# Layer-norm statistics moved from VectorE to ScalarE in a two-layer model

## The diff under test

ScalarE computes mean and variance of the norms 1, 2 and 3 in two passes of four 128x128 activations each: the first writes a copy scaled by -1/D whose sum over the row is minus the mean, the second squares the deviation from it and sums. The norm after the mixer (0) stays with VectorE's statistics. GpSimd divides the sum of squares by D as it adds epsilon, and no longer negates the mean. VectorE keeps the scaling of the feed-forward output, now at 22 in place of 24. ScalarE's statistics stand at 0, at 21 and at 24; GpSimd's scales for the norm before the feed-forward part move from 21 to 22, its addition of the output from 25 to 27. The copies go to buffers that are free at that time.

```diff
@@ -141,7 +141,8 @@
     st = sb("ln_stats", [P, 4, TJ, 6])
     mv = sb("ln_mean_var", [P, 4, TJ, 2])
     rs = sb("ln_rstd", [P, 4, TJ])
-    nm = sb("ln_minus_mean", [P, 2, TJ])
+    nm = sb("ln_minus_mean", [P, 4, TJ])
+    dev = sb("ln_square_dev", [P, 4, TJ])
     nb = sb("ln_bias", [P, 2, TJ])
     rx = sb("ln_rstd_x", [P, 2, TJ])
     bx = sb("ln_bias_x", [P, 2, TJ])
@@ -197,8 +198,8 @@
     mo_var = signal("gpsimd", "mo_var", 4, 4)
     mo_added = signal("gpsimd", "mo_added", 1, 1)
 
-    a_stats = signal("vector", "a_stats", 2)
-    a_var = signal("gpsimd", "a_var", 8)
+    a_stats = signal("scalar", "a_stats", 2)
+    a_var = signal("gpsimd", "a_var", 7)
     a_rstd = signal("gpsimd", "a_rstd")
     a_norm = signal("scalar", "a_norm")
     h_norm = signal("scalar", "h_norm")
@@ -229,8 +230,8 @@
     du_here = [signal("sync", f"du_here{k}", 32 * NBLK // 2) for k in range(2)]
     c_here = [signal("sync", f"c_here{k}", 16 * NG0 // CL) for k in range(CL)]
 
-    f_stats = signal("vector", "f_stats", 2, 2)
-    f_var = signal("gpsimd", "f_var", 3, 3)
+    f_stats = signal("scalar", "f_stats", 2, 2)
+    f_var = signal("gpsimd", "f_var", 2, 2)
     f_rstd = signal("gpsimd", "f_rstd", 1, 1)
     f_norm = signal("scalar", "f_norm", 1, 1)
     f_turned = signal("tensor", "f_turned", 1, 1)
@@ -248,7 +249,7 @@
     g2_gelu = signal("scalar", "g2_gelu", 1, 2)
     f3_ready = signal("tensor", "f3_ready", 1, 2)
     f3_read = signal("vector", "f3_read", 1, 2)
-    fo_stats = signal("vector", "fo_stats", 2, 4)
+    fo_stats = signal("scalar", "fo_stats", 2, 4)
     fo_var = signal("gpsimd", "fo_var", 4, 8)
     fo_added = signal("gpsimd", "fo_added", 1, 2)
 
@@ -603,6 +604,36 @@
                                             scale=scale[:, j:j + 1])
             return last
 
+        def stats(s, at, src, over, done):
+
+            for j in range(TJ):
+                last = nc.scalar.activation(over(j), src(j), ACT.Copy, scale=-1.0 / D,
+                                            accum_out=nm[:, at, j:j + 1])
+            last.then_inc(done.sem, 1)
+            act.wait_ge(done.sem, done.at(s, 1))
+            hold(act)
+            for j in range(TJ):
+                last = nc.scalar.activation(over(j), src(j), ACT.Square, bias=nm[:, at, j:j + 1],
+                                            accum_out=dev[:, at, j:j + 1])
+            last.then_inc(done.sem, 1)
+
+        def a_stat(s):
+            act.wait_ge(a_rstd.sem, a_rstd.at(s - 1))
+            hold(act)
+            stats(s, 1, lambda j: Xj(s, j), lambda j: rn[:, j, :], a_stats)
+
+        def f_stat(s):
+            act.wait_ge(mo_added.sem, mo_added.at(s))
+            hold(act)
+            act.wait_ge(f_rstd.sem, f_rstd.at(s - 1))
+            hold(act)
+            stats(s, 2, lambda j: Xj(s, j), lambda j: fx[:, j, :], f_stats)
+
+        def f_out_stats(s):
+            act.wait_ge(f3_read.sem, f3_read.at(s))
+            hold(act)
+            stats(s, 3, lambda j: fo[:, j, :], lambda j: fr[:, 0, j * D:(j + 1) * D], fo_stats)
+
         def a_normalize(s):
             act.wait_ge(a_rstd.sem, a_rstd.at(s))
             hold(act)
@@ -703,6 +734,8 @@
             if m == 0:
 
                 act.wait_ge(used.sem, used.at(used_step))
+                if ready is f1_ready:
+                    act.wait_ge(fo_stats.sem, fo_stats.at(s - 1))
             nc.scalar.activation(fr[:, m, :], p_f[:, :], ACT.Copy,
                                  scale=W(scale)[:, m:m + 1]).then_inc(read.sem, 1)
 
@@ -711,6 +744,8 @@
             nc.scalar.activation(to[:, :, :], fr[:, :, :], func).then_inc(done.sem, 1)
 
         def prepare(s, b, at):
+            if at == 0:
+                a_stat(s)
             if at == 3:
                 a_normalize(s)
             if at == 6:
@@ -732,6 +767,8 @@
                 read_uz(s, b, NH + (at - 43) // 2)
 
         def feed(s, at):
+            if at == 21:
+                f_stat(s)
             if at == 23:
                 f_normalize(s)
             if at == 26:
@@ -748,6 +785,8 @@
         def feed_end(s, at):
             if at in (6, 9, 12, 15):
                 f_read(g2_ready, g2_read, "h2_s", g1_gelu, s, s, (at - 6) // 3)
+            if at == 24:
+                f_out_stats(s)
             if at == 15:
                 f_activate(s, g2_read, g2_gelu, fg, ACT.Gelu)
 
@@ -826,10 +865,6 @@
             dve.wait_ge(mo_read.sem, mo_read.at(s))
             stats(s, 0, lambda j: mo[:, j, :], mo_stats)
 
-        def a_stat(s):
-            dve.wait_ge(a_rstd.sem, a_rstd.at(s - 1))
-            stats(s, 1, lambda j: Xj(s, j), a_stats)
-
         def softplus_mask(s, b):
 
             dve.wait_ge(sp_ln.sem, sp_ln.at(s))
@@ -854,11 +889,6 @@
             nc.vector.tensor_tensor_scan(flat(pair(hs, j)), flat(pair(dA, j)), flat(p_dr[:, :, :]), 0.0,
                                          ALU.mult, ALU.add).then_inc(scanned.sem, 1)
 
-        def f_stat(s):
-            dve.wait_ge(mo_added.sem, mo_added.at(s))
-            dve.wait_ge(f_rstd.sem, f_rstd.at(s - 1))
-            stats(s, 2, lambda j: Xj(s, j), f_stats)
-
         def f_gate(s, m):
 
             dve.wait_ge(f2_ready.sem, f2_ready.at(s, m + 1))
@@ -869,30 +899,24 @@
                                            scalar=W("w2_s")[:, m:m + 1], in1=fr[:, m, :],
                                            op0=ALU.mult, op1=ALU.mult).then_inc(f_gated.sem, 1)
 
-        def f_out_stats(s):
+        def f_out_scale(s):
             dve.wait_ge(f3_ready.sem, f3_ready.at(s))
             dve.wait_ge(fo_added.sem, fo_added.at(s - 1))
             nc.vector.tensor_tensor(fo[:, :, :], p_f[:, :].rearrange("p (j d) -> p j d", j=TJ),
                                     W("w3_s").rearrange("p (a d) -> p a d", a=1).broadcast_to([P, TJ, D]),
                                     ALU.mult).then_inc(f3_read.sem, 1)
-            dve.wait_ge(f3_read.sem, f3_read.at(s))
-            stats(s, 3, lambda j: fo[:, j, :], fo_stats)
 
         def prepare(s, b, at):
-            if at == 0:
-                a_stat(s)
             if at == 39:
                 softplus_mask(s, b)
 
         def feed(s, at):
-            if at == 21:
-                f_stat(s)
             if at in (41, 44, 47, 50):
                 f_gate(s, (at - 41) // 3)
 
         def feed_end(s, at):
-            if at == 24:
-                f_out_stats(s)
+            if at == 22:
+                f_out_scale(s)
 
         def mix_end(s, b, at):
             if at == 7:
@@ -935,27 +959,29 @@
 
             pool.wait_ge(stats.sem, stats.at(s))
             hold(pool)
-            nc.gpsimd.tensor_scalar(to, mv[:, at, :, 1], LN_EPS, None, ALU.add).then_inc(var.sem, 1)
+            if at == 0:
+                nc.gpsimd.tensor_scalar(to, mv[:, at, :, 1], LN_EPS, None, ALU.add).then_inc(var.sem, 1)
+            else:
+                nc.gpsimd.tensor_scalar(to, dev[:, at, :], 1.0 / D, LN_EPS, ALU.mult, ALU.add).then_inc(var.sem, 1)
             pool.wait_ge(var.sem, var.at(s, 1))
             nc.gpsimd.tensor_tensor(to, to, half_neg[:, :], ALU.pow).then_inc(var.sem, 1)
 
         def a_scales(s, b):
 
 
-            r, v = rx[:, b, :], mv[:, 1, :, 1]
+            r, v = rx[:, b, :], dev[:, 1, :]
             pool.wait_ge(a_norm.sem, a_norm.at(s - 1))
             pool.wait_ge(h_norm.sem, h_norm.at(s - 2))
             rstd(s, 1, a_stats, a_var, r)
-            nc.gpsimd.tensor_scalar(nm[:, 0, :], mv[:, 1, :, 0], -1.0, None, ALU.mult).then_inc(a_var.sem, 1)
-            pool.wait_ge(a_var.sem, a_var.at(s, 3))
+            pool.wait_ge(a_var.sem, a_var.at(s, 2))
             nc.gpsimd.tensor_tensor(tmp[:, :], r, r, ALU.mult).then_inc(a_var.sem, 1)
-            nc.gpsimd.tensor_tensor(bx[:, b, :], nm[:, 0, :], r, ALU.mult).then_inc(a_var.sem, 1)
+            nc.gpsimd.tensor_tensor(bx[:, b, :], nm[:, 1, :], r, ALU.mult).then_inc(a_var.sem, 1)
+            pool.wait_ge(a_var.sem, a_var.at(s, 4))
+            nc.gpsimd.tensor_tensor(tmp[:, :], tmp[:, :], v, ALU.mult).then_inc(a_var.sem, 1)
             pool.wait_ge(a_var.sem, a_var.at(s, 5))
-            nc.gpsimd.tensor_tensor(tmp[:, :], tmp[:, :], v, ALU.mult).then_inc(a_var.sem, 1)
+            hold(pool)
+            nc.gpsimd.tensor_scalar(tmp[:, :], tmp[:, :], 1.0 / D, RMS_EPS, ALU.mult, ALU.add).then_inc(a_var.sem, 1)
             pool.wait_ge(a_var.sem, a_var.at(s, 6))
-            hold(pool)
-            nc.gpsimd.tensor_scalar(tmp[:, :], tmp[:, :], RMS_EPS, None, ALU.add).then_inc(a_var.sem, 1)
-            pool.wait_ge(a_var.sem, a_var.at(s, 7))
             nc.gpsimd.tensor_tensor(tmp[:, :], tmp[:, :], half_neg[:, :], ALU.pow).then_inc(a_var.sem, 1)
             pool.wait_ge(a_var.sem, a_var.at(s))
             nc.gpsimd.tensor_tensor(s2[:, :], tmp[:, :], r, ALU.mult)
@@ -1018,8 +1044,12 @@
 
         def normalize(s, t, at, var):
             pool.wait_ge(var.sem, var.at(s, 2))
```

(15 more changed lines are left out.)

## The computation

```python
def _L0_attn_ref(x, norm_w, ...):                 # after a layernorm of x
    xn = x * rsqrt(mean(x * x) + 1e-6) * norm_w
    u, z = split(xn @ in_proj_w.T)                 # 256 + 256
    u = silu(causal_conv(u, conv_w, conv_b))       # 4 taps
    dt, Bm, Cm = split(u @ x_proj_w.T)             # 8, 32, 32
    dt = softplus(dt @ dt_proj_w.T + dt_proj_b)
    # per position: h = exp(dt*A) * h + dt*B*u ;  y = sum_n h*C     (256 x 32 states)
    y = (scan(...) + u * D) * silu(z)
    return x + y @ out_proj_w.T

def _L0_ffn_ref(x, ...):                           # after a layernorm of x
    h = silu(lin1(x)) * lin2(x)                    # 128 -> 512
    h = gelu(h1(h)); h = gelu(h2(h))               # 512 -> 512, twice
    return lin3(h)                                 # 512 -> 128

x = x + _layernorm(_L0_attn_ref(_layernorm(x), ...))
x = x + _layernorm(_L0_ffn_ref(_layernorm(x), ...))
# then the second layer: attention and mixture of experts, in the same form
```

## Where the time went without the edit

| | |
|---|---|
| time, median of 3 runs | 4355.18 us |
| profiled execution, its own time | 4354.97 us |
| its span | 4353.2 us |
| TensorE matmul busy | 3686.2 us (85%) |
| VectorE busy | 3496.3 us (80%) |
| ScalarE busy | 2353.1 us (54%) |
| GpSimd busy | 2101.7 us (48%) |
| the same in 1060 to 1220 us (first layer), of 160 us | TensorE 132.12, VectorE 141.08, ScalarE 97.56, GpSimd 122.54 |
| granted TensorE clock in that stretch | 0.88 |

### Profiler output for the unedited kernel

How to read it: one execution, slowest core, us unless ns; L and a number is a source line. 1 busy time by engine, 2 the same in 40 slices (tenths; PEclk the granted TensorE clock), 3 DMA queues, 4 the chain that set the end, 5 groups by cost and what they waited for, 6 DMA issues and landing times. The chain is left out here.

```text
span 4353.2 us, 52924 instructions
## 1 busy us (share of the span) xinstructions
PE 3686.2 (85%) x12710; PEld 1304.4 (30%) x12710; DVE 3496.3 (80%) x5399; ACT 2353.1 (54%) x3591; POOL 2101.7 (48%) x1358
## 2 busy tenths in 40 slices
PE   3888878888788887888886699999999969999999
PEld 0222222222222222222222133333333324444444
DVE  2998999989999899998981588788888857667766
ACT  2665566755666556665662166666666623333333
POOL 2877788777887788877881122122222210000000
PEclk7898888988889888998898599899989879999999
DMA  3111111111111111111110211111111100000000
GB/s 116 56 48 64 64 56 43 49 62 65 55 42 51 61 65 54 42 53 59 65 54 32 81 58 42 49 59 44 46 59 54 41 23 6 5 5 5 5 8 8
DMA packets 104363, 201.81 MB, mean 46 GB/s; under 512 B 7406, under 2 KB 30846, under 8 KB 103710
## 3 DMA queue, kind: packets, MB, share of 16 engines
q1 hardware_dynamic: 104094, 199.47, 13.3%
HBM read 161.22 MB, written 37.29 MB: 46 GB/s over the span
## 5 line engine op out<-in xcount | busy, mean ns | idle before, releaser
L1009 POOL TENSOR_TENSOR state<-state,c_rep 128x1024 f32<-128x1024 f32 x512 | 1203.4, 2359 | 414.6 <-DVE state L854 388.2
L854 DVE TENSOR_TENSOR_SCAN state<-decay,p_drive 128x1024 f32<-128x1024 f32 x512 | 1170.7, 2287 | 57.2 <-DVE p_drive L846 17.2
L1692 DVE TENSOR_REDUCE row_max<-p_scores 128x1 f32<-128x512 f32 x1088 | 685.5, 679 | 160.2 <-PE p_scores L1438 158.4
L1586 ACT ACTIVATE probs_T<-p_scores_T 128x512 f32<-128x512 f32 x1024 | 563.6, 597 | 342.6 <-PE p_scores_T L1456 337.9
L687 ACT ACTIVATE decay<-dt_rep,a_neg 128x511 f32<-128x511 f32 x1030 | 672.6, 711 | 111.1 <-DVE state L854 102.9
L846 DVE TENSOR_TENSOR p_drive<-dtu_rep,p_b 128x1024 f32<-128x1024 f32 x512 | 627.0, 1225 | 91.4 <-DMA dtu_rep<-dt_scratch 29.3
L450 PE MATMUL p_y<-state,w 128*32 128x512 f32 x2064 | 618.3, 682 | 0.0
L439 PE MATMUL p_b<-b_parts,pick_b 128*128 128x512 bf16 x514 | 218.5, 426 | 341.0 <-DVE p_drive L846 339.8
L1438 PE MATMUL p_scores<-k_stack,q_stack 72*128 72x512 bf16 x1088 | 454.4, 430 | 31.2 <-DMA q_stack<-q_k_scratch 20.3
L1456 PE MATMUL p_scores_T<-q_stack,k_stack 75*128 75x512 bf16 x1024 | 413.1, 413 | 56.3 <-DMA q_stack<-minus_max_parts 44.7
L706 ACT ACTIVATE ffn_raw<-p_ffn,w 128x512 f32<-128x512 f32 x208 | 142.4, 685 | 500.5 <-PE p_ffn L510 250.5
(11 more groups left out here) (231 smaller groups left out, 4794.2 us busy)
## 6 DMA issues: line engine op xcount, KB each, us to landing
c_rep<-c_scratch SPq DMA_DIRECT2D x136, 256.0 KB
dt_rep<-dt_scratch SPq DMA_DIRECT2D x132, 256.0 KB
dtu_rep<-dt_scratch SPq DMA_DIRECT2D x132, 256.0 KB
k_stack<-q_k_scratch SPq DMA_DIRECT2D x216, 96.0 KB
q_stack<-q_k_scratch SPq DMA_DIRECT2D x216, 96.0 KB
dt_scratch<-dt_dtu SPq DMA_DIRECT2D x34, 512.0 KB, 5.4
q_k_scratch<-q_k_parts SPq DMA_DIRECT2D x36, 384.0 KB, 2.8
w<-w_in SPq DMA_DIRECT2D x1, 4456.0 KB, 14.4
```

The costliest lines, as they stand in the source:

```text
L854: nc.vector.tensor_tensor_scan(flat(pair(hs, j)), flat(pair(dA, j)), flat(p_dr[:, :, :]), 0.0, ALU.mult, ALU.add).then_inc(scanned.sem, 1)
L1009: nc.gpsimd.tensor_tensor(pair(hs, j), pair(hs, j), crep[:, j % NG0, :].unsqueeze(1).broadcast_to([P, 2, T]), ALU.mult)\
L1586: nc.scalar.activation(pt[:, i % RP, :], p_st[i % 2][:, :], ACT.Exp).then_inc(exped.sem, 1)
L1692: nc.vector.tensor_reduce(mx[:, j, h:h + 1], p_s[i % 3][:, :], AX.X, ALU.max).then_inc(maxed.sem, 1)
```

## A guess before measuring

VectorE was taken to set the first layer's pace. Losses of 2 us (first norm) and 0.8 us (others) per sample, 45 us, plus 5 us for the last sample's chain, gave 4405 us, range 4330 to 4475.

## On the chip

Change in run time: +1.6%.

The changed kernel took 4424.8 us (median of 4 runs, 4417.73 to 4435.63) against 4355.6 us, a ratio of 1.0162 with a 95% interval of 1.0134 to 1.0190: 69 us slower.

What follows compares the result with a forecast made beforehand.

Steps and rivals of the forecast that it cites:

- Who sets the pace: First layer: VectorE's product-and-scan pairs set the pace; taking three norms' statistics off it is worth 70 us if nothing interferes.
- Price of the statistics on ScalarE: ScalarE: eight 128x128 activations take 3.3 us; with summed outputs and the wait between passes, 4 to 5 us per norm.
- Norm before the mixer: First norm: later statistics and scales slip TensorE's transpose and VectorE's read; some 2 us lost per sample, not 1.3 gained.
- Later scales ahead of the feed-forward normalization: Before the feed-forward part: later GpSimd scales delay ScalarE's normalization by about 3 us.
- the output norm's cost on ScalarE: Between ScalarE's feed-forward normalization and the decay: output norm's statistics add 4 to 5 us, against 6 us of slack.
- Decays late: VectorE's scans: decays arrive late after 7 to 8 us of delay; VectorE ends the stretch 1 to 3 us later.
- The sum: Whole kernel: about 2.8 us more per sample, 45 us, plus 5 us for the last sample's uncovered chain.
- The rival that I named: Summed activations cost little, slack holds them, two thirds of VectorE's saving survives: near 4310 us; faster by over 0.3%: 0.21.

## Looking back

### Why the prediction was right in sum, and which steps failed

**The largest part of the 69 us comes from GpSimd's place in the change, not from ScalarE's work.** The scales of the norm before the feed-forward part stand one pair of states later in GpSimd's list. That move alone, with every statistic left on VectorE, took 4420.7 us against 4350.7 us of the kernel before (ratio 1.0166, 1.0142 to 1.0190). Taken out of the full change, it left 4379.3 us, 29 us above before instead of 69 (ratio 1.0083, 1.0063 to 1.0103). The second part is the output norm on ScalarE, 3 us of work ahead of the activation of u. With that norm also left on VectorE, at its old place, the kernel took 4364.4 us, 14 us above before. The shares depend on the order: with the output norm alone moved and the scales in place the kernel lost 51 us (4405.6 us). The full change with only the output norm taken out was not run.

**Who sets the pace.** I took VectorE as the pace of the first layer and its relief as worth 70 us if nothing got in the way. Its busy time did fall by 77 us, 19 of them in a softplus mask that the change does not touch. But GpSimd's run from the softplus exponential to VectorE's gating was packed before as well, with 0.09 us between the end of the product before it and its start, and the gating had almost no wait (1.5 us in all). So there was next to no room for the exponential to come later. In the change it comes 5.8 us later, and the lateness is passed on (waits in 15 samples of the changed kernel, total us, times, longest):

```profile
POOL dt_dtu L995 <- ACT layer_out L699: 69.3, 15, 4.7
PE p_pre L432 <- ACT z L669: 63.1, 15, 4.2
DVE ffn_gated L898 <- PE p_ffn L493: 57.2, 15, 3.8
```

VectorE waited 166 us more for TensorE in three waits: for this gating, for the second read of y and for the spread of B. The saving was eaten whole. That the chain and not the amount of ScalarE's work does this is borne out by one more kernel: with the norms before the mixer and before the feed-forward part on ScalarE, 6 us more work per sample, and the exponential where it was, the kernel lost only 14 us, and its gating waited 55.2 us for TensorE.

**Price of the statistics on ScalarE: put too high.** I put 4 to 5 us on a norm; it took 2.95 us. The first-pass activations took 0.29 us each, those with a bias from memory 0.39, and reading the sum out 0.19, overlapped with the next. The Trainium skill ("ScalarE: Activation LUTs", What ACT_TABLE_LOAD costs) gives 186 ns plus 0.833 ns per column for an activation with constant scale and bias, and 93 ns more for each operand that is a column in memory; by that 128 columns take 293 and 386 ns, an estimate that this trace agrees with (295 and 390 ns on average).

**Norm before the mixer: wrong.** I forecast 2 us lost per sample, because its later scales would hold up TensorE's transpose and with it VectorE's read of y. With only this norm moved the kernel took 4347.6 us (ratio 0.9990, 0.9972 to 1.0009), and VectorE waited 41.7 us for y in all, against 43.7 before. The first layer was 25 us shorter, 1.7 us per sample; not all of that need be the change's, as the granted clock in it was 0.91 against 0.89. What holds the transpose is not the normalization alone: TensorE runs eight matmuls of the feed-forward part just before it, 4.62 us in the kernel before:

```profile
1061.09 4.62 PE L510 MATMUL p_ffn<-ffn_gated,w 128*128 128x512 f32 x8
1065.55 0.60 PE L386 MATMUL p_pre<-w,rms_normed 128*128 128x128 f32 x4
```

The changed kernel still ended them after its normalization was done, so the delay had room:

```profile
1092.45 4.67 PE L511 MATMUL p_ffn<-ffn_gated,w 128*128 128x512 f32 x8
1096.95 0.60 PE L387 MATMUL p_pre<-w,rms_normed 128*128 128x128 f32 x4
```

There the normalization had ended at 1095.7. In the kernel before it was done at 1061.5 and the transpose came at 1065.6: a slack of 4 us that could be read, where I took the transpose as tied to the normalization.

**Later scales ahead of the feed-forward normalization: right, and under-weighted.** I said that they delay it by about 3 us: 2.9 us with the move alone, 1.7 us in the full change, where VectorE's scans come earlier. I carried this as one of two parts beside the output norm's cost on ScalarE, and summed both to 0.8 us per sample. Putting the scales back took 40 of the 69 us away.

**Decays late: the wrong path.** I expected VectorE to wait for decays, the exponentials that its scans use. Its waits for them were 4.0 us in all before and 4.4 after; the lead of three pairs held. What came late was u, for which TensorE stands still in front of the next spread of B (87.0 us in all; VectorE then waits 73.5 us for the spread, against no wait before), and the exponential, for which GpSimd stands still.

**The sum: 50 us forecast, 69 measured.** Two errors partly cancelled: a loss at the mixer's norm that did not exist (2 us per sample), and a loss behind the feed-forward norm put at 0.8 us per sample, where the first layer alone grew by 78 us in 15 samples, 5.2 us each. That the time fell near the forecast is in part luck. The rival that I named, most of VectorE's saving kept near 4310 us, was met by no kernel: the fastest, with only the norm before the mixer moved, took 4347.6 us.

**What stays open.** The loss grows with the lateness of the exponential, but not in proportion: with the scales alone later, 3.0 us of it cost 3.6 us per sample; in the full change 5.8 us cost 5.2. Nor do the parts add up. The output norm alone lengthened the first layer by 65 us; together with the other two, scales at their old place, by 31 us. The later scales cost 70 us alone, but the kernel with the later scales and that norm's statistics on ScalarE lost only 20 us (ratio 1.0057, 1.0034 to 1.0080). I didn't separate why. The granted clock is not the cause of the loss (0.88 in the changed kernel's first layer, 0.89 before; in the kernel with ScalarE's activation of z later in its list it was 0.87, and the first layer 25 us shorter than in the change), but it moves small differences.

### What to carry to other kernels

When work moves between engines in lists that run in order, the small instructions that follow it move too: look at what stands in front of each of them on its own engine. Four-column scales placed behind one 2.4 us product cost more here by themselves (70 us) than 9 us of new work per sample on the engine that received it, with the scales in place (29 us). An engine that is 90% busy need not set the pace alone: find the waits that are near zero at the joints of the other chains, since an earlier arrival there turns into a wait.

### What the runs showed of the hardware

VectorE's softplus mask, a product of two operands in SBUF, fell from 2569 to 1470 ns on average (43.7 to 25.0 us in all) without being touched. In the sample of before it began at 1134.24 while GpSimd multiplied a pair from 1133.33 to 1135.67, and ended at 1136.76; in the sample of after it began first, and GpSimd's product was the longer one. Before:

```profile
1133.33 2.34 POOL L1009 TENSOR_TENSOR state<-state,c_rep 128x1024 f32<-128x1024 f32 x1
1134.24 2.52 DVE L837 SCALAR_TENSOR_TENSOR z<-dt_dtu,z 128x1024 f32<-128x1024 f32 x1
```

After:

```profile
1169.60 1.36 DVE L872 SCALAR_TENSOR_TENSOR z<-dt_dtu,z 128x1024 f32<-128x1024 f32 x1
1169.82 3.35 POOL L1035 TENSOR_TENSOR state<-state,c_rep 128x1024 f32<-128x1024 f32 x1
```

This product takes 2.36 us elsewhere: in both samples the one that started second took longer, by about what was left of the first. The Trainium skill ("SBUF — State Buffer", SBUF: two separate sides) calls the port pair of the two engines "an exclusive lock, not a bandwidth split" for such operands, and both samples agree to within 0.3 us.

The part behind the first layer, with some 100 us of its last sample's end, took from 2036.9 us (the change with ScalarE's activation of z later in its list, granted clock 0.93 in it) to 2078.2 us (only the norm before the mixer moved, 0.91) in the profiled runs, a scatter as large as the smaller effects. Runs of one kernel differ the same way: the ten runs with only the norm before the feed-forward part moved went from 4364.80 us at a mean granted clock of 0.910 to 4405.05 us at 0.898. So the 15-sample stretch of the first layer tells some kernels apart whose times do not, as long as its own clock is looked at too.
